# Three-layer graph attention kernel: first weights turned on TensorE, score rows by transposing a stride-zero column, four score banks in layer 1

## What was changed

- W1 turned isn't loaded; TensorE turns W1 (8 turns of 128x128, two banks), ScalarE and VectorE evict one bank each, and wa1 reads that. The load of the first turned adjacency moves ahead of the second x.
- Layer 2: the columns go out in one VectorE step (ends_c) scaled by the negative slope, with the constant already in; TensorE turns the source column, read with stride zero as a 128x128 tile, once per half (r_c); ScalarE adds the target column and applies the slope, once per half. parts_c, termsT_c, terms_c and t_c go.
- Layer 3: r_d is made in the same way from ends_d, in place of 6 matmuls of 256 columns with source_hi and source_lo.
- Layer 1: t_b puts one head in each of four banks, where before each bank held one half of the nodes for two heads; l_b is done by pair of heads and not by half.
- The 13 matmuls on zeros (warmA) stand ahead of wa2 and the 5 (warmB) at the start; 4 more (warmC) stand near the end. All orders but that of the stores are new.

```diff
 ORDER = {
     "pe": """
-        warmA@0 xnT_a0.0@0 xnT_a1.0@1 b1@2 wa1@3 xnT_a0.1@4 xnT_a1.1@5 xlHB0.0@6 xlLB0.0 xlHB1.0@7 xlLB1.0
-        xlHA0.0@0 termsT_a.0@1 xlHA1.0@3 xlLA0.0 xlLA1.0 t_b.0@2,6,1,7 xlHB0.1@4 xlHB1.1@0 xlLB0.1 warmB@3 wa2@3
+        warmB@0 b1@0 w1T@1,2 xnT_a0.0@3 xnT_a1.0@4 wa1@5 xlHA0.0@6 xlHA1.0@7 xlHB0.0@1 xlLB0.0 xlHB1.0@2
+        xlLB1.0 xnT_a0.1@0 xlLA0.0 xlLA1.0 termsT_a.0@3 xnT_a1.1@5 xlHB0.1@4 xlLB0.1 xlHB1.1@6 t_b.0@0,1,5,3
+        xlLB1.1 xlHA0.1@7 xlLA0.1 warmA@2 wa2@2 xnT_a0.2@3 termsT_a.1@5 pT_bB0.0@0 pT_bA0.0@1 xnT_a1.2@7
...
-        whH1.3@5 whL0.3 whL1.3 r_d.3@0 pT_d0.1@4 pT_d1.1@2 o_d0.1@1 o_d1.1@7 pT_d0.2@3 pT_d1.2@4 o_d0.2@2
-        o_d1.2@0 pT_d0.3@1 pT_d1.3@3 o_d0.3@6 o_d1.3@4
+        xnT_d1.3@4 pT_d1.1@5 whH0.3@3 whL0.3 whH1.3@0 whL1.3 r_d.3@6 o_d0.1@2 o_d1.1@1 pT_d0.2@4 o_d0.2@5
+        pT_d1.2@7 warmC@6 pT_d0.3@6 o_d1.2@2 pT_d1.3@4 o_d0.3@3 o_d1.3@1
     """,
...
-WARM = {"warmA": 13, "warmB": 5}
+WARM = {"warmA": 13, "warmB": 5, "warmC": 4}
...
+            load(0, adjT, adj_turned, in_adjT)
             load(1, x_in, x, in_x)
-            sp.dma_start(w1T, w1_turned.rearrange("(h f) k -> f h k", f=F)).then_inc(in_w1T, 16)
-            load(0, adjT, adj_turned, in_adjT)
...
+            def w1T_out():
+                act.wait_ge(w1T_mm, 1)
+                nc.scalar.activation(w1T[:, 0:2, :].rearrange("p h k -> p (h k)"), banks_of("w1T", None, None)[0], ACT.Copy).then_inc(w1T_done[0], 1)
...
-            def l_b_step(b, n):
-
-                act.wait_ge(t_b_mm, half(b, n))
-                for two in banks_of("t_b", None, b)[2 * n:2 * n + 2]:
-                    last = slope(two)
-                last.then_inc(l_b_done, 1)
-
-            def l_c_step(b):
-
-                act.wait_ge(t_c_mm, whole(b))
-                slope(banks_of("t_c", None, b)[0]).then_inc(l_c_done, 1)
+            def l_b_of(b, i):
+
+                act.wait_ge(t_b_mm[i], whole(b))
+                for h in PAIRS[i]:
+                    last = slope(banks_of("t_b", None, b)[h])
+                last.then_inc(l_b_done[i], 1)
+
+            def l_c_step(b, n):
+
+                act.wait_ge(r_c_mm, whole(b))
+                wait(act, pT_c_mm, half(b, n, 2))
+                nc.scalar.activation(s_c[b % 2][:, n, :], banks_of("r_c", None, b)[0][:, 0:N], ACT.Prelu, bias=ends_c[b % 2][:, n, 1:2],
+                                     scale=1.0, alpha=1 / SLOPE).then_inc(l_c_done, 1)
...
+            def w1T_out():
+                dve.wait_ge(w1T_mm, 2)
+                nc.vector.tensor_copy(w1T[:, 2:4, :].rearrange("p h k -> p (h k)"), banks_of("w1T", None, None)[1]).then_inc(w1T_done[1], 1)
+
...
+            def ends_c_step(b, n):
+
+                dve.wait_ge(xl_c_mm, half(b, n))
+                wait(dve, l_c_done, half(b, n, 2))
+                if b == 0:
+                    dve.wait_ge(b2_done, 2)
+                nc.vector.scalar_tensor_tensor(ends_c[b % 2][:, n, :], banks_of("xl_cH", n, b)[0][:, D2:D2 + 2], -SLOPE, ends_c_less[:],
+                                               ALU.mult, ALU.add).then_inc(ends_c_done, 1)
...
+                nc.vector.tensor_scalar(ends_d[b % 2][:, n, :], banks_of("whH", n, b)[0][:, D3:D3 + 2], -SLOPE, None, ALU.mult).then_inc(ends_d_done, 1)
...
+            def w1_turned():
+
+                dst = take_banks(pe, "w1T", None, None)
+                pe.wait_ge(ident_done, 1)
+                pe.wait_ge(in_w1, 16)
+                for h in range(H):
+                    for k in range(KC):
+                        at = h % 2 * D + k * P
+                        last = nc.tensor.transpose(dst[h // 2][:, at:at + P], w1_sb[:, k, h * F:(h + 1) * F], ident[:])
+                    if h % 2 == 1:
+                        last.then_inc(w1T_mm, 1)
+
             def wa1():
 
                 dst, = take_banks(pe, "wa1", None, None)
-                pe.wait_ge(fills_done, 1)
-                pe.wait_ge(in_w1T, 16)
+                pe.wait_ge(w1T_done[0], 1)
+                pe.wait_ge(w1T_done[1], 1)
                 pe.wait_ge(in_att, 16)
...
+            def source_row(b, name, ends, ready, done):
+
+                dst, = take_banks(pe, name, None, b)
+                pe.wait_ge(ready, half(b, 1))
+                for n in range(NC):
+                    last = nc.tensor.transpose(dst[:, n * P:(n + 1) * P], ends[b % 2][:, n, 0:1].to_broadcast([P, P]), ident[:])
+                last.then_inc(done, 1)
+
             def r_d_step(b):
-
-                dst, = take_banks(pe, "r_d", None, b)
-                pe.wait_ge(hT_lo_d_done, half(b, 1))
-                if b == 0:
-                    pe.wait_ge(source_lo_done, 1)
-                products = [(w, h, k) for h, w in ((hT_hi_d, source_hi), (hT_hi_d, source_lo), (hT_lo_d, source_hi)) for k in range(KC)]
-                for at, (w, h, k) in enumerate(products):
-                    last = nc.tensor.matmul(dst[:, 0:N], w[:, k, :], h[b % 2][:, :, k, :], start=(at == 0), stop=(at == len(products) - 1))
-                last.then_inc(r_d_mm, 1)
+                source_row(b, "r_d", ends_d, ends_d_done, r_d_mm)
+
+            def r_c_step(b):
+                source_row(b, "r_c", ends_c, ends_c_done, r_c_mm)
```

More of the change, by code:

```diff
@@ L41 @@
[L41 to L50, removed]
@@ new lines @@
+        xlHB1.2@6 xlLB1.2 xlLA1.1 o_bB1.0 xlHA0.2@1 w2_sums@7 termsT_a.2@0 pT_bA0.1@6 pT_bB0.1@3 xlLA0.2
+        t_b.2@7,2,5,0 xnT_a0.3@6 o_bA0.1@3 wa3@4 xnT_a1.3@1 xl_cH0.0@6 o_bB0.1 xl_cL0.0 xl_cH1.0@2 xl_cL1.0
+        pT_bB1.1@7 pT_bA1.1@0 xlHB0.3@5 xlHB1.3@6 xlLB0.3 r_c.0@3 o_bA1.1@0 xlHA1.2@7 xlLA1.2 xlLB1.3
+        xlHA0.3@1 pT_c0.0@3 o_bB1.1 termsT_a.3@2 pT_bA0.2@7 pT_c1.0@3 xlLA0.3 o_c0.0@5 o_c1.0@6 pT_bA1.2@3
+        pT_bB0.2@2 t_b.3@7,0,5,6 xl_cH0.1@4 xlHA1.3@3 xl_cL0.1 o_bA0.2@1 xnT_d0.0@2 xl_cH1.1@0 xl_cL1.1
@@ new lines @@
+        xnT_d1.0@7 pT_bB1.2@5 r_c.1@6 o_bB0.2 whH0.0@2 whH1.0@7 whL0.0 whL1.0 xlLA1.3 o_bA1.2@6 xl_cH0.2@4
+        r_d.0@0 pT_c0.1@5 o_bB1.2 pT_c1.1@1 pT_bA0.3@3 o_c0.1@2 pT_bA1.3@5 o_c1.1@0 pT_bB0.3@1 xl_cH1.2@6
+        xl_cL0.2 xl_cL1.2 pT_bB1.3@2 o_bA0.3@0 r_c.2@3 o_bB0.3 xnT_d0.1@5 o_bA1.3@1 xnT_d1.1@7 whH0.1@2
+        whL0.1 pT_d0.0@4 o_bB1.3 whH1.1@5 whL1.1 o_d0.0@3 r_d.1@6 xl_cH0.3@7 xl_cH1.3@4 xl_cL0.3 xl_cL1.3
+        pT_c0.2@0 pT_c1.2@1 r_c.3@6 pT_d1.0@3 o_c0.2@0 o_c1.2@1 pT_c0.3@6 o_d1.0@3 pT_c1.3@0 o_c0.3@7
@@ L53 @@
+        o_c1.3@1 xnT_d0.2@4 pT_d0.1@6 xnT_d1.2@3 whH0.2@0 whL0.2 whH1.2@7 whL1.2 xnT_d0.3@2 r_d.2@1
+        xnT_d1.3@4 pT_d1.1@5 whH0.3@3 whL0.3 whH1.3@0 whL1.3 r_d.3@6 o_d0.1@2 o_d1.1@1 pT_d0.2@4 o_d0.2@5
+        pT_d1.2@7 warmC@6 pT_d0.3@6 o_d1.2@2 pT_d1.3@4 o_d0.3@3 o_d1.3@1
     """,
     "dve": """
-        setup_dve bn_a.0 aggr_a.0 veps_a.0 w1_lo bn_a.1 aggr_a.1 veps_a.1 hT_lo_a0.0 hT_lo_a1.0 wa1_lo bn_a.2
-        bn_a.3 aggr_a.2 parts_a0.0 xl_outB0.0 parts_a1.0 aggr_a.3 negT.0 veps_a.2 xl_outB1.0 hT_lo_a0.1
@@ new lines @@
+        e_bB1.0 inv_bB0.0 e_bA1.0 xl_outA0.1 negT.1 inv_bB1.0 xl_outB0.1 xl_outB1.1 wa2_lo inv_bA1.0
+        hT_lo_a0.2 hT_lo_a1.2 aggr_a.3 e_bA0.1 e_bA1.1 e_bB0.1 veps_a.3 inv_bA0.1 h1_b0.0 parts_a0.2
+        parts_a1.2 inv_bB0.1 mask_d.0 xl_outB0.2 xl_outB1.2 xl_outA1.1 e_bB1.1 negT.2 h1_b1.0 inv_bB1.1
+        xl_outA0.2 inv_bA1.1 hT_lo_a0.3 b2_less e_bA0.2 e_bA1.2 e_bB0.2 ends_c0.0 e_bB1.2 mask_d.1 inv_bA0.2
+        h1_b0.1 ends_c1.0 parts_a0.3 hT_lo_a1.3 mask_d.2 e_c0.0 e_c1.0 xl_outA1.2 inv_bA1.2 inv_bB0.2
@@ new lines @@
+        inv_c0.0 parts_a1.3 inv_c1.0 xl_outB0.3 xl_outB1.3 negT.3 h1_b1.1 y_c0.0 y_c1.0 wa3_lo bn_d0.0
+        bn_d1.0 xl_outA0.3 aggr_d.0 veps_d.0 inv_bB1.2 e_bA0.3 e_bA1.3 e_bB0.3 e_bB1.3 ends_c0.1 ends_c1.1
+        hT_lo_d0.0 hT_lo_d1.0 inv_bA0.3 e_c0.1 mask_d.3 ends_d0.0 inv_bB0.3 h1_b0.2 xl_outA1.3 ends_d1.0
+        e_c1.1 inv_bB1.3 inv_c0.1 inv_bA1.3 inv_c1.1 h1_b1.2 y_c0.1 e_d0.0 y_c1.1 bn_d0.1 bn_d1.1 top8_d0.0
+        aggr_d.1 ends_c0.2 ends_c1.2 veps_d.1 rest_d0.0 top16_d0.0 e_d1.0 top8_d1.0 rest_d1.0 hT_lo_d0.1
@@ L75 @@
+        top8_d1.2 top16_d0.2 rest_d1.2 e_d0.3 e_d1.3 kept_d0.2 top16_d1.2 top8_d0.3 kept_d1.2 rest_d0.3
+        top8_d1.3 top16_d0.3 elu_d0.1 rest_d1.3 kept_d0.3 top16_d1.3 elu_d1.1 kept_d1.3 elu_d0.2 elu_d1.2
+        elu_d0.3 add_d0.3 elu_d1.3 add_d1.3
     """,
     "act": """
[L77 to L78 removed]
@@ new lines @@
+        pT_outA0.1 pT_outB0.1 p_bB1.1 hT_hi_a0.3 l_bA.2 hT_hi_a1.3 l_bB.2 p_bA0.2 u_b0.1 xl_c_out0.0 p_bA1.2
+        p_bB0.2 pT_outA1.1 pT_outB1.1 wa3_hi l_c0.0 l_c1.0 xl_c_out1.0 p_c0.0 pT_c_out0.0 p_c1.0 w3_hi
+        u_b1.1 pT_c_out1.0 terms_a.3 pT_outA0.2 p_bB1.2 pT_outA1.2 l_bA.3 l_bB.3 pT_outB0.2 p_bA0.3 p_bA1.3
+        hT_hi_d0.0 p_bB0.3 hT_hi_d1.0 l_c0.1 l_c1.1 u_b0.2 xl_c_out0.1 xl_c_out1.1 p_c0.1 pT_outB1.2 p_bB1.3
+        wh_out0.0 p_c1.1 pT_c_out0.1 l_d0.0 l_d1.0 u_b1.2 pT_c_out1.1 p_d0.0 pT_outA0.3 pT_outA1.3
@@ new lines @@
+        pT_outB0.3 wh_out1.0 pT_outB1.3 p_d1.0 l_c0.2 hT_hi_d0.1 xl_c_out0.2 l_c1.2 xl_c_out1.2 hT_hi_d1.1
```

(116 more changed lines are left out.)

108 lines of the change are left out of this document (37 added, 71 removed).

## What the kernel has to compute

```python
def gat_layer(x, mask, W, a_src, a_dst, bias, concat):       # layers 1 (H=4, F=128, concat) and 2 (H=1, F=256)
    xl = (x @ W).reshape(B, N, H, F)
    asrc = einsum('bnhf,hf->bnh', xl, a_src); adst = einsum('bnhf,hf->bnh', xl, a_dst)
    e = leaky_relu(asrc[:, :, None, :] + adst[:, None, :, :], 0.2)
    attn = softmax(where(mask[..., None], e, -1e9), axis=1)
    out = einsum('bsdh,bshf->bdhf', attn, xl)                 # concat, or mean over the heads
    return out + bias

h = relu(layernorm(x)); mask = (h_adj > 0) | eye              # h_adj is adj
x = x + gat_layer(elu(gat_layer(h, mask, W1, ...)), mask, W2, ...)
h = relu(layernorm(x))
Wh = h @ W                                                     # layer 3
e = leaky_relu((Wh @ a1)[:, :, None] + (Wh @ a2)[:, None, :], 0.2)
attention = softmax(where(adj > 0, e, -9e15), axis=2)
attention = where(attention < 16th largest of the row, 0, attention)
x = x + elu(attention @ Wh)
```

## The kernel as it stood

| what | before |
|---|---|
| time, median of 3 runs | 114.6 us (114.45 to 115.12) |
| span of the profiled execution, slowest core (core 4) | 113.8 us |
| spans of the 8 cores | 109.8 (core 6, mean clock 0.984), 110.6 (core 3, 0.964), the others 111.8 to 113.8 (0.950 to 0.953) |
| busy: PE, PEld, DVE, ACT, POOL | 101.2, 89.8, 83.5, 81.4, 56.5 us |
| chain that ended last: PE, issue, ACT, DVE, DMA | 78%, 6%, 5%, 3%, 3% |
| first use of the loaded W1 (ACT w_hi L468) | 7.63 us |
| mean of one L540 (128x512, slope of the scores on ScalarE), of one L559 (128x256, the same for layer 3) | 590 ns, 489 ns |
| mean of one L503 128x512 eviction on ScalarE | 598 to 604 ns |
| L914 on zeros, at 1.24 us | x13, 5.73 us |

### Profiler output for the unedited kernel

One profiled execution on the slowest core, in us unless ns is written; L12 is line 12 of the kernel. 1 busy time (PEld: TensorE's weight loads), 2 busy tenths in 40 slices (PEclk: granted clock), 3 DMA queues, 4 the chain that ended last, 5 costly groups with the idle time before them and its releaser, 6 DMA issues.

```text
span 113.8 us, 2575 instructions; the slowest of 8 cores (109.8 to 113.8 us)
## 1 busy us (share of the span) xinstructions
PE 101.2 (89%) x724; PEld 89.8 (79%) x724; DVE 83.5 (73%) x355; ACT 81.4 (72%) x231; POOL 56.5 (50%) x91
## 2 busy tenths in 40 slices
PE   5982599999999999999999999999999997796750
PEld 2320599879989999989889999999998996764430
DVE  6409026798737995489879887596878989999942
ACT  4032020499889998999998899977699448879870
POOL 6061500469830396999797667413406874002340
PEclk9998555899999999999999999999999999999998
DMA  2999998960000000000000000000000110000132
GB/s 51 177 259 298 261 272 204 334 218 10 0 0 0 9 0 0 3 3 6 0 0 0 0 6 0 0 6 0 6 0 0 46 46 0 0 9 0 49 138 92
DMA packets 6864, 7.12 MB, mean 63 GB/s; under 512 B 577, under 2 KB 6337, under 8 KB 6850
## 3 DMA queue, kind: packets, MB, share of 16 engines
q1 hardware_dynamic: 6850, 6.96, 22.4%
HBM read 5.91 MB, written 1.05 MB: 61 GB/s over the span
## 4 chain that ended last, share of the span: by engine, by line
PE 78%; issue 6%; ACT 5%; DVE 3%; DMA 3%; POOL 2%; ACTq 0%; DVEq 0%; POOLq 0%
PE bank L990 18%; PE bank L1079 13%; PE bank L966 12%; PE bank L1013 11%; PE bank L996 9%; PE bank L933 3%; PE bank L1060 3%; DMA x_in<-in_x 3%; PE bank L920 2%; PE bank L983 2%; PE bank L1131 2%; ACT p_d L528 2%; ACT r_d L622 2%; POOL xn_a L416 1%; PE bank L914 1%
## 5 line engine op out<-in xcount | busy, mean ns | idle before, releaser
L432 POOL TENSOR_SCALAR s_b<-s_b,inv_b 128x256 f32<-128x256 f32 x32 | 15.3, 496 | 12.1 <-DVE inv_b L799 12.1
L528 ACT ACTIVATE s_b<-s_b,min_b 128x256 f32<-128x256 f32 x32 | 16.0, 513 | 0.3 <-DVE min_b L716 0.3
L1079 PE MATMUL bank<-pT_b,xl 128*128 128x128 f32 x128 | 15.8, 275 | 0.0
L1079 PEld LDWEIGHTS bank<-pT_b,xl 128*128 128x128 f32 x128 | 15.0, 192 | 0.0
L420 POOL TENSOR_TENSOR h1T_lo<-h1T,h1T_hi 128x512 fp32r<-128x512 f32 x8 | 10.2, 1286 | 6.2 <-DVE h1T L810 6.1
L716 DVE CUSTOM_DVE_ANT_0 s_b<-bank,maskT 128x256 f32<-128x256 f32 x32 | 11.8, 420 | 0.7 <-ACT bank L540 0.6
L540 ACT ACTIVATE bank<-bank 128x512 f32<-128x512 f32 x20 | 10.7, 590 | 1.5 <-PE bank L1060 1.2
L404 POOL TENSOR_TENSOR rstd_a<-veps_a,minus_half 128x2 f32<-128x2 f32 x4 | 2.8, 699 | 15.5 <-DVE veps_a L740 15.5
L456 POOL TENSOR_TENSOR u_d<-u_d,y 128x256 f32<-128x256 f32 x6 | 4.6, 775 | 11.6 <-DVE u_d L889 11.6
L990 PE MATMUL bank<-w_hi,hT_hi_a 128*128 128x264 f32 (+1 forms) x32 | 10.2, 336 | 0.0
L503 ACT ACTIVATE pT_b<-bank 128x512 f32<-128x512 f32 x16 | 9.1, 598 | 0.7 <-PE bank L966 0.7
(11 more groups left out here) (145 smaller groups left out, 299.2 us busy)
## 6 DMA issues: line engine op xcount, KB each, us to landing
x_in<-in_x SPq DMA_DIRECT2D x4, 256.0 KB, 8.3
adjT<-in_adj_turned SPq DMA_DIRECT2D x4, 256.0 KB, 8.8
adj_d<-in_adj SPq DMA_DIRECT2D x4, 256.0 KB, 8.4
out_x<-u_d SPq DMA_DIRECT2D x8, 128.0 KB, 1.7
s_b<-in_w SPq DMA_DIRECT2D x1, 512.0 KB, 6.3
s_b<-in_w_turned SPq DMA_DIRECT2D x1, 512.0 KB, 9.5
u_b<-in_w_turned SPq DMA_DIRECT2D x1, 512.0 KB, 9.8
h1T<-in_w SPq DMA_DIRECT2D x1, 512.0 KB, 10.8
```

Of the source, the lines that this page charges most:

```text
L432: last = nc.gpsimd.tensor_scalar(s[:, n, h, :], s[:, n, h, :], inv_b[b % 2][:, n, h:h + 1], 1.0, ALU.mult, ALU.mult)
L528: last = nc.scalar.activation(dst[:, i, :], src[:, i, :], ACT.Exp, bias=bias[:, i:i + 1], scale=-1.0, accum_out=sums[:, i:i + 1])
L1079: last = nc.tensor.matmul(to, xl[b % 2][:, k, h * F:(h + 1) * F], pT_b[b % 2][:, n, h, k, :], start=(k == 0), stop=(k == KC - 1))
```

## Measured

New time over old: 1.057, so slower.

The kernel after takes 120.59 us (119.94 to 120.98, 4 runs) against 114.53 us (113.14 to 115.12, 4 runs) of the kernel before: ratio 1.057, 95% interval 1.048 to 1.066. It is 6.1 us slower; 110.8 us were predicted. Some executions on this chip are slower at a lower clock, whatever the kernel: the times and ratios given here are those of the others.

The account below looks back on a forecast made before the run. TensorE was taken to set the pace from 12.7 to 92.9 us, with layer 3 of the last graphs running engine to engine behind it. Sum: 114.6 - 3.3 - 3.2 + 1.7 + 1.0 = 110.8 us, between 107.8 and 113.6.

Parts of the forecast that it names:

- the new orders: Instruction orders of the engines: new ones may cost or give some tenths of a us; no term in the sum.
- The start: Up to wa1 and the projections: wa1 near 11.5 us, 1.5 to 2 us earlier; with the clock gain, -3.3 us.
- The full clock: At the start: dense TensorE work begins some 4 us sooner, so full clock comes sooner, another 1 to 2 us.
- The 13 matmuls on zeros ahead of wa2: TensorE ahead of wa2: thirteen in place of five add 8 x 0.22 = +1.7 us.
- The middle: TensorE work per graph: 1.24 us go, two pairs of turns come; -0.8 us for each of four graphs, -3.2 us.
- ScalarE holding it back: ScalarE, 11.88 of 12 us busy from 48 to 60 us, holds back part of TensorE's saving: +1.0 us.
- The tail: Layer 3's r_d waits for the projection and a VectorE step but is 0.5 us shorter: about even; warmC in idle time.
- The strongest way to the other side: Short warming keeps the clock low, layer 1 lacks filler, ScalarE limits: gains used up, 115.5 us; slower had chance 0.08.

## Review

### Why the prediction was wrong

**The main cause, and the step that failed with it: the new orders, forecast at some tenths.** The new orders put VectorE's first mask step (an adjacency made into the mask of the first graph's scores) beside GpSimd's making of the low part of W2. The mask then took 2.48 us instead of 0.68, the first graph's scores came late, TensorE ran dry (1.2 us idle between 28 and 32 us), and its granted clock fell to 0.50 (1.2 GHz) from about 31 to 38 us in the slowest core. Moving the mask alone took the kernel from 120.59 to 116.37 us, and moving GpSimd's step alone, on a second chip, to 115.93 us: 4.2 and 4.7 of the 6.1 us, or by the ratios to the kernel before from 1.057 to 1.020 and to 1.012. In the slowest cores 2.4 us of it lie ahead of the first masked scores, and 2.1 us between the first and the last of layer 1, where the clock was low; the orders there are the same, and what differs first of all is the pace. The cores of the kernel after bear this out: four of them, whose clock was back earlier, need 37.8 to 37.9 us for this stretch, the other four 39.6 to 39.8, and all eight 37.5 to 37.6 with the mask early, where the clock stays at 1.00. The forecast had no term for a VectorE step that GpSimd holds up.

The Trainium skill, "SBUF — State Buffer", section "Who interferes with whom", says that a VectorE instruction with two SBUF inputs contends with a GpSimd instruction that reads SBUF, and that the order of issue decides which of the two is blocked. This case's traces agree: the mask reads adjT and off_diag, GpSimd had started 0.25 us earlier, and the mask ended 0.55 us behind GpSimd's end, so that most of its own 0.68 us came after it.

**The start, forecast 3.3 us shorter: this step failed too.** The forecast let wa1, the product of W1 with the attention vectors, start at 11.5 us. It took 1.0 us for b1, the two matmuls that spread the first bias, from the trace before, but there it ran behind 13 matmuls on zeros, at full pace. Behind 5 of them and 4.2 us of idling for its load it took 2.04 us, the turns of W1 1.90 us, and wa1 began at 12.5 us; in the median of the cores it began at 11.4 us, and before at 10.9. From 12.7 to 11.5 us would have been 1.2 us, and not the 1.5 to 2 that the forecast made of it. With the 13 put back at the start b1 and the turns took 1.09 us each in core 0, and wa1 1.92 us instead of 3.55. The full clock did not come sooner either: TensorE's steps were at half pace until about 21 us, as before (20.5), although it was busy from 7.7 us on. With the orders of the kernel before, and layer 2's row and the four banks in them, turning W1 on TensorE cost 1.5 us against loading it turned (115.45 and 113.96 us). There the turns were done at 9.5 us in core 0, and wa1 waited until 11.7 us for VectorE to take out the second bank, a step that stood late in its list. The first masked scores came at 27.0 us in the slowest core, 3.0 us later than before and not 3 earlier. Without the held mask the start is still no gain: with the mask early they came at 23.5 us in the median of the cores, and before at 22.6.

**The 13 matmuls on zeros ahead of wa2, where 5 stood, forecast at +1.7 us.** Probably too much in this kernel: they ran from 24.6 to 27.5 us, while TensorE would have waited for the mask. With 5 there and 13 at the start it idled 2.30 us at the same place. Their cost without the held mask was not measured by itself.

**The middle, forecast at -3.2 us of TensorE work and +1.0 for ScalarE holding it back.** Not told apart cleanly. With the mask early, the way from the first to the last masked scores of layer 1 took 37.5 us in the slowest core, where before it took 40.8; in the kernel after 2.1 of these 3.3 us were lost again, where the clock was low. But TensorE does 317 instructions there (core 5, mask early) and no longer 350 (core 1, before), and behind it 297 where it had 295, although every graph has fewer to do: the new orders also moved work from the middle into the tail. So that 3.3 us lies close to the forecast 3.2 is in part luck. And in the orders of the kernel before layer 2's row and the four banks, 1.2 us less for TensorE behind the start, moved the time by nothing (ratio 0.999, 0.995 to 1.004). So less TensorE work alone was not time here.

**The tail, forecast even: this step failed, and its cause is open in part.** From the last masked scores to the end it is 52.0 us instead of 49.0, with the mask early too (52.1). There VectorE is what is full: from 72 to 108 us it is busy for 33.4 of 36 us with the mask early, where before it was for 30.9. Its groups behind 62 us, before (core 1) and with the mask early (core 5), as busy us and mean ns, then idle us ahead of them:

```profile
L883 DVE SCALAR_TENSOR_TENSOR p_d<-p_d,top_d 128x256 f32<-128x256 f32 x8 | 3.6, 479 | 0.0
L889 DVE SCALAR_TENSOR_TENSOR u_d<-u_d,r_d 128x256 f32<-128x256 f32 x8 | 3.2, 415 | 1.7 <-ACT r_d L622 1.7
L716 DVE CUSTOM_DVE_ANT_0 s_d<-s_d,mask_d 128x256 f32<-128x256 f32 x8 | 3.2, 429 | 1.0 <-ACT s_d L559 1.0
L832 DVE SCALAR_TENSOR_TENSOR y<-bank,inv_c,x_in 128x256 f32<-128x256 f32 x6 | 2.9, 479 | 1.0 <-PE bank L1013 0.9
L716 DVE CUSTOM_DVE_ANT_0 s_c<-bank,maskT 128x256 f32<-128x256 f32 x6 | 2.4, 419 | 0.6 <-ACT bank L540 0.6
```

```profile
L699 DVE CUSTOM_DVE_ANT_0 s_d<-s_d,mask_d 128x256 f32<-128x256 f32 x8 | 5.3, 670 | 0.1
L871 DVE SCALAR_TENSOR_TENSOR p_d<-p_d,top_d 128x256 f32<-128x256 f32 x8 | 4.4, 549 | 0.0
L878 DVE SCALAR_TENSOR_TENSOR u_d<-u_d,r_d 128x256 f32<-128x256 f32 x8 | 4.1, 512 | 1.1 <-ACT r_d L619 1.1
L699 DVE CUSTOM_DVE_ANT_0 s_c<-s_c,maskT 128x256 f32<-128x256 f32 x6 | 3.5, 591 | 0.0
L820 DVE SCALAR_TENSOR_TENSOR y<-bank,inv_c,x_in 128x256 f32<-128x256 f32 x6 | 2.8, 473 | 0.0
```

The steps that read two operands from SBUF grew: s_d by 2.1 us, p_d by 0.8, u_d by 0.9, and s_c, which the change moved from PSUM into SBUF, by 1.1. y, which reads PSUM, did not. In the same stretches GpSimd is busy for 23.0 us with 31 instructions where it had 18.7 us with 25, as the xb_c steps of two graphs (3.2 us) now stand there:

```profile
63.70:112.40 48.70, 41.12 (x295) 37.40 (x293) 38.79 (x155) 37.11 (x109) 18.73 (x25) 0.99 0.07 23
```

```profile
61.60:113.40 51.80, 43.06 (x297) 36.90 (x295) 42.39 (x154) 37.56 (x115) 23.01 (x31) 0.98 0.06 22
```

VectorE is busy 3.6 us longer, and the stretch is 3.1 us longer. That would be the mechanism of the first mask again, but here it is read from two traces only; no run with xb_c (layer 2's bias added to x, on GpSimd) elsewhere was made.

One part of it can be ruled out. With the orders of the kernel before, layer 2's scores in SBUF and W1 loaded, s_c is longer still, while s_d keeps its length (core 1, behind 61 us):

```profile
L706 DVE CUSTOM_DVE_ANT_0 s_c<-s_c,maskT 128x256 f32<-128x256 f32 x6 | 4.5, 776 | 0.1
L706 DVE CUSTOM_DVE_ANT_0 s_d<-s_d,mask_d 128x256 f32<-128x256 f32 x8 | 3.3, 436 | 0.2 <-ACT s_d L564 0.2
```

There the tail takes 48.7 us in the median of the cores, not more than the 49.1 before. So the move of layer 2's scores into SBUF did not lengthen the tail by itself. The 3 us came with the new orders, or with what was only run in them: layer 3's row made by turns, and the 4 matmuls on zeros near the end.

**The strongest way to the other side** was named as a low clock behind a short warming and too little filler in layer 1, with ScalarE as the limit and 115.5 us. The low clock at the start did come (half pace until 21 us). The idle TensorE and the low clock from 31 us on came from a held VectorE step that the prediction had not in view, and the tail came on top. ScalarE was not fuller than before (80.0 us busy, 81.4 before).

**What is left.** With the mask early, W1 loaded turned and the 13 matmuls back at the start, the kernel takes 115.53 us (ratio 1.005, 1.000 to 1.011): the gain in the middle (37.4 us for 40.8) and the loss in the tail (52.0 us for 49.1) nearly cancel. The parts for the kernel after overlap and don't add up exactly: 4.2 to 4.7 us for the held mask, and 0.7 to 1.5% for the new start, as one compares with the run that moved GpSimd's step (1.012, same chip) or with the one that moved the mask (1.020).
